# Two quantizers recast: sign and magnitude in place of a shifted peel in stage P, and one ScalarE pass over two lanes in stage Q2

## The chip, the cores and the metric

The kernel runs on one Trainium2 chip, on 8 cores at once. Every core does the same program on its own element of the batch (8 sequences of 2048 tokens of width 2048), and the cores exchange nothing. The metric is the device time of the slowest core in microseconds; lower is better.

## The reference

One layer: a small selective scan with a residual and a layer norm, then a feed-forward block in which activations are quantized to 8 bits and weights to three values, again with residual and layer norm. The parts that matter here are the two activation quantizations:

```python
def _act_quant(x):
    scale = QB / jnp.maximum(jnp.max(jnp.abs(x), axis=-1, keepdims=True), EPS)   # QB = 127
    q = jnp.clip(jnp.round(x * scale), -QB - 1, QB) / scale
    return x + jax.lax.stop_gradient(q - x)

def _bitlinear(x, w):
    return jnp.einsum('bsd,od->bso', _act_quant(x), _weight_quant(w))

h = x * jax.lax.rsqrt(jnp.mean(x * x, axis=-1, keepdims=True) + EPS) * w_norm
gv = _bitlinear(h, w_gv)                       # first quantization: h, 2048 wide
value, gate = jnp.split(gv, 2, axis=-1)
u = value * jax.nn.silu(gate)
out = _bitlinear(u, w_out)                     # second quantization: u, 8192 wide
return residual + out
```

## The kernel before

All activations are kept transposed: features on the 128 partitions, tokens on the free axis. The 2048 tokens are worked in NTS = 4 slices of TS = 512. A feature width of 2048 is DC = 16 blocks of 128, the hidden width of 8192 is HC = 64 blocks. A core goes through these stages in order:

1. The scan, and the mean magnitudes of the weights (about the first 780 us).
2. Stage P, the loop at line 577. For each token slice: output projection of the scan, residual, layer norm, RMS norm, the row maximum, and the first quantization, whose integers go to `q1`.
3. F1, lines 986 to 1129: for 64 hidden blocks the weights are loaded and made ternary, TensorE forms value and gate, and `u` goes to DRAM (`u_sp`).
4. F15: the row maximum of `u` becomes the scales `s2b` and `c2b`.
5. Q2 and F2, lines 1233 to 1544. `emit_q2_slice(ts)` quantizes `u` for one token slice and stores the integers to `q2_sp`; `emit_f2_loads_mms(ts)` multiplies that slice with the ternary output weights in two halves of 512 matmuls (`dg` 0 and 1); `emit_f2_epilogue(ts)` does residual and layer norm. The order of emission is Q2 of slice 0, and then for each slice: its F2 loads and matmuls, Q2 of the next slice, the epilogue of this one. So the quantization of slice ts+1 runs on VectorE and ScalarE while TensorE multiplies slice ts. The last slice's F2 has no Q2 beside it.

Each engine runs its instructions in the order in which they were emitted. The helper class `SyncEng` (line 65, so that nearly every VectorE and ScalarE instruction is shown with line 80) adds to each instruction an increment of the engine's own counter, `sV` for VectorE and `sA` for ScalarE, and a wait of the same engine for it. Other engines wait for values of these counters, which the code computes ahead: Q2 counts on 20 VectorE instructions and 18 ScalarE instructions for each pair.

**The quantization of stage P** (lines 854 to 884). The scaled values lie in `hbuf`, 128x8192, worked in two halves `hh` of 128x4096. No rounding instruction is used: the fraction is peeled. For k = 0 to 7 a `tensor_scalar` compares the rest with a threshold and yields 0 or a power of two in `paby`, and a `tensor_tensor` subtracts it from the rest in `res1`. After 8 such steps (the comparison is shifted by 128, so that signs need no care), a `scalar_tensor_tensor` takes the rest from the value, and ScalarE subtracts 128 and casts to bf16 into `q1`. `paby` is the buffer of both halves, so VectorE waits for ScalarE's cast of one half before it begins the next (`pcast`). The next slice's first ScalarE block (the copies of `pwo` to `res1`, line 597) waits for `prev_q1ts`. `sgn_p` is allocated and not used here.

**The quantization in Q2** (`emit_q2_slice`). `u` is taken in units of 128x1024. Two units are a pair `p`, and each has its own lane, one half of the buffers `ub2`, `zt2`, `mq2` and `q2c`; there are NP = 16 pairs for each slice. For a pair: GpSimd's queue loads each unit of `u` in two transfers (line 1257) once VectorE has finished the same lane of the pair before (`vfin`). VectorE multiplies by `s2b`. Then 8 steps k follow: ScalarE takes the sign of the lane's rest (shifted by 0.5) into `mq2`, and VectorE adds `HYB_S[k]` times the sign to the rest in `zt2`. The two lanes are emitted alternately and each waits for its own lane only. At the end VectorE forms `ub2 - zt2`, and ScalarE casts each lane to bf16 into `q2c` and issues its store.

`mid_cb` is called by ScalarE between pairs 7 and 8 of a slice: it waits for the first half of F2's matmuls and copies 8 blocks of `pout` to `o_ts`. TensorE's second half waits for these copies by `dg1_gate`, a value of ScalarE's counter.

Of the kernel before, what the change touches and what calls it, by code (L numbers as in the profile page):

```python
# [8 lines left out]
ALU = mybir.AluOpType  # L9
AF = mybir.ActivationFunctionType  # L10
# [7 lines left out]
TS = 512  # L18
NTS = S // TS
# [67 lines left out]
def build_program(upto="F2", dbg=()):  # L87
# [28 lines left out]
    sV = Sem(st, nc, "sV")  # L116
    sA = Sem(st, nc, "sA")
# [93 lines left out]
    @blk.gpsimd  # L211
    def _(g):
        for k in range(DC):
            sLG.inc(g.dma_start(out=xbf[:, k * S:(k + 1) * S],
                                in_=xT[k * 128:(k + 1) * 128, :]), 16)
        for k in range(DC):
            sLG.inc(g.dma_start(out=wi_s[:, k * NSC:(k + 1) * NSC],
                                in_=wiT[k * 128:(k + 1) * 128, :]), 16)
        for k in range(DC):
            sLG.inc(g.dma_start(out=wg_s[:, k * NSC:(k + 1) * NSC],  # L220
                                in_=wgT[k * 128:(k + 1) * 128, :]), 16)
        sLG.inc(g.dma_start(out=wdt_s[:], in_=wdtT[:]), 16)
        for k in range(KST):
            sLG.inc(g.dma_start(out=wb_s[:, k * 128:(k + 1) * 128], in_=wbrep[k]), 16)
        for k in range(KST):
            sLG.inc(g.dma_start(out=wc_s[:, k * 128:(k + 1) * 128], in_=wcrep[k]), 16)
        sLG.inc(g.dma_start(out=wo_s[:], in_=woT[:]), 16)
# [344 lines left out]

    pA_v, pA_a, pA_m = sV.n, sA.n, sMM.n
    prev_q1ts = None
    prev_pcast = None
    prev_xadd_end = None
    for ts in range(NTS):
        abase_evac = sA.n
# [274 lines left out]

        HW = DC * TS // 2
        for hh in range(2):
            @VEC
            def _(v, ts=ts, hh=hh, tok_ln1sp=tok_ln1sp, pcast=prev_pcast):
                if hh == 0:
                    v.wait_ge(sLn1.h, tok_ln1sp)
                if pcast is not None:  # L860
                    v.wait_ge(sA.h, pcast)
                hb = hbuf[:, hh * HW:(hh + 1) * HW]
                for k in range(8):
                    v.tensor_scalar(out=paby[:],
                                    in0=(hb if k == 0 else res1[:, 0:HW]),
                                    scalar1=float(2.0 ** (7 - k)) - 128.5,
                                    scalar2=float(2.0 ** (7 - k)),
                                    op0=ALU.is_ge, op1=ALU.mult)
                    v.tensor_tensor(out=res1[:, 0:HW],
                                    in0=(hb if k == 0 else res1[:, 0:HW]),  # L870
                                    in1=paby[:], op=ALU.subtract)
                v.scalar_tensor_tensor(out=paby[:], in0=res1[:, 0:HW],
                                       scalar=-1.0, in1=hb,
                                       op0=ALU.mult, op1=ALU.add)
            tok_pq = sV.n

            @SCA
            def _(sc, ts=ts, hh=hh, tok_pq=tok_pq):
                sc.wait_ge(sV.h, tok_pq)
                sc.activation(  # L880
                    out=q1[:, ts * DC * TS + hh * HW:ts * DC * TS + (hh + 1) * HW],
                    in_=paby[:], func=AF.Copy, bias=-128.0)
            prev_pcast = sA.n
        prev_q1ts = tok_pq

    tok_q1 = sV.n
    tok_ln1_all = sLn1.n
# [345 lines left out]
    def emit_q2_slice(ts, mid_cb=None):  # L1233
        vb, ab = sV.n, sA.n

        def soff(p):
            return 8 if (mid_cb is not None and p >= NP // 2) else 0
        for u in range(HC // 2):
            pp, lane = divmod(u, 2)
            vfin[(ts, u)] = vb + 20 * pp + 19 + lane  # L1240
        sl = slice(ts * TS, (ts + 1) * TS)

        @blk.gpsimd
        def _(g, ts=ts):
            for u in range(HC // 2):
                lane = u % 2
                if ts == 0:
                    g.wait_ge(*TOK[("usp", 2 * u)])
                    g.wait_ge(*TOK[("usp", 2 * u + 1)])
                    if u < 2:  # L1250
                        for h_, v_ in BND:
                            g.wait_ge(h_, v_)
                if ts > 0 or u >= 2:
                    pu = (ts, u - 2) if u >= 2 else (ts - 1, u + HC // 2 - 2)
                    g.wait_ge(sV.h, vfin[pu])
                for half in range(2):
                    tk = rUB.inc(u, g.dma_start(
                        out=ub2[:, (2 * lane + half) * TS:(2 * lane + half + 1) * TS],
                        in_=u_sp[2 * u + half, :, ts * TS:(ts + 1) * TS]))
                ub2_toks[(ts, u)] = tk  # L1260

        @VEC
        def _(v, ts=ts, vb=vb, ab=ab, sl=sl):
            s2bc = s2b.ap()[:, sl].rearrange("p (c w) -> p c w", c=1) \
                                  .broadcast_to((128, 2, TS))
            for p in range(NP):
                for lane in range(2):
                    u = 2 * p + lane
                    v.wait_ge(*ub2_toks[(ts, u)])
                    ubv = ub2.ap()[:, lane * 2 * TS:(lane + 1) * 2 * TS] \  # L1270
                             .rearrange("p (c w) -> p c w", c=2)
                    v.tensor_tensor(out=ubv, in0=ubv, in1=s2bc, op=ALU.mult)
                for k in range(8):
                    for lane in range(2):
                        c0, c1 = lane * 2 * TS, (lane + 1) * 2 * TS
                        v.wait_ge(sA.h, ab + 18 * p + soff(p) + 2 * k + lane + 1)
                        v.scalar_tensor_tensor(
                            out=zt2[:, c0:c1],
                            in0=mq2[:, c0:c1], scalar=HYB_S[k],
                            in1=(ub2 if k == 0 else zt2)[:, c0:c1],  # L1280
                            op0=ALU.mult, op1=ALU.add)
                for lane in range(2):
                    c0, c1 = lane * 2 * TS, (lane + 1) * 2 * TS
                    v.scalar_tensor_tensor(
                        out=mq2[:, c0:c1], in0=zt2[:, c0:c1], scalar=-1.0,
                        in1=ub2[:, c0:c1], op0=ALU.mult, op1=ALU.add)
        assert sV.n == vb + 20 * NP

        @SCA
        def _(sc, ts=ts, vb=vb, ab=ab):  # L1290
            for p in range(NP):
                if mid_cb is not None and p == NP // 2:
                    mid_cb(sc)
                for k in range(8):
                    for lane in range(2):
                        c0, c1 = lane * 2 * TS, (lane + 1) * 2 * TS
                        sc.wait_ge(sV.h, vb + 20 * p
                                   + (1 + lane if k == 0 else 2 * k + 1 + lane))
                        sc.activation(out=mq2[:, c0:c1],
                                      in_=(ub2 if k == 0 else zt2)[:, c0:c1],  # L1300
                                      func=AF.Sign, bias=pbh[:])
                for lane in range(2):
                    u = 2 * p + lane
                    c0, c1 = lane * 2 * TS, (lane + 1) * 2 * TS
                    sc.wait_ge(sV.h, vfin[(ts, u)])
                    pu = ((ts, u - 2) if u >= 2
                          else (ts - 1, u + HC // 2 - 2) if ts > 0 else None)
                    if pu is not None:
                        sc.wait_ge(*st_tok[pu])
                    sc.activation(out=q2c[:, lane * 1024:(lane + 1) * 1024],  # L1310
                                  in_=mq2[:, c0:c1], func=AF.Copy, bias=-0.5)
                    st_tok[(ts, u)] = rQ2S.inc(lane, sc.dma_start(
                        out=q2_sp[ts, u // 2, :, (u % 2) * 1024:(u % 2 + 1) * 1024],
                        in_=q2c[:, lane * 1024:(lane + 1) * 1024]))
        assert sA.n == ab + 18 * NP + (8 if mid_cb is not None else 0)

    prev_next_ok = None
    prev_res2 = None
# [214 lines left out]

    emit_q2_slice(0)
    for ts in range(NTS):
        dg1_gate = sA.n + (18 * (NP // 2) + 8 if ts + 1 < NTS else 8)
        f2_m0 = emit_f2_loads_mms(ts, dg1_gate)
        if ts + 1 < NTS:
            emit_q2_slice(ts + 1, mid_cb=mk_evdg0(ts, f2_m0))
        else:  # L1540
            @SCA
            def _(sc, ts=ts, f2_m0=f2_m0, cb=mk_evdg0(ts, f2_m0)):
                cb(sc)
        emit_f2_epilogue(ts, f2_m0)
# [53 lines left out]
```

## Time and profile before

| | us |
|---|---|
| runs of the kernel | 7436.86 and 7472.57, median 7454.72 |
| the profiled execution | 7437.15 |
| its slowest core's span (core 6) | 7435.6 |
| spans of the 8 cores | 7400.2 to 7435.6 |
| mean granted TensorE clock of the cores | 0.704 to 0.707 |

The profile shows one execution on its slowest core. The span runs from the first to the last instruction. "Busy" is the time in which an engine's instructions run, and says nothing by itself of what sets the end; for that there is the chain of waits, followed back from the last instruction. An "idle before" names the wait that ended last before an instruction.

### The profile page before, as it was taken

The numbers are of one execution on the slowest core, as the hardware profiler recorded it, in microseconds if no ns is written. First come the engines' busy times: TensorE is split into PE (matmuls) and PEld (weight loads), VectorE is DVE, ScalarE is ACT, GpSimd is POOL, SyncE is SP. The second block draws the span as 40 slices with busy tenths as digits, with TensorE's granted clock in tenths as the row PEclk, the third lists the DMA queues.
The fourth block names the chain that finished last, engine by engine and source line by source line (L and its number), as shares of the span: only waits on it lengthen the run. The fifth ranks groups of instructions, "written<-read, shape, count | busy, mean of one in ns | idle before, by whom it ended". The sixth has DMA issues, their size and how long they took to land.

```text
span 7435.6 us, 49096 instructions; the slowest of 8 cores (7400.2 to 7435.6 us)
## 1 busy us (share of the span) xinstructions
PE 3246.6 (44%) x13138; PEld 1323.8 (18%) x13138; DVE 4194.4 (56%) x3313; ACT 3052.1 (41%) x2962; POOL 350.1 (5%) x663
## 2 busy tenths in 40 slices
PE   2200202111067777877777775000560714436086
PEld 0000000000023333333333332000220202112032
DVE  3845384665754444444444445777777576567612
ACT  3520212122144444444444442666565465456511
POOL 2011000000000000000000000000000000000000
PEclk8555555555588888888888887555885857668587
DMA  8998201001033333333333331112443415334233
GB/s 196 323 337 257 82 4 42 23 23 36 7 122 122 113 128 125 119 121 120 128 122 122 116 125 51 62 60 76 136 139 110 139 55 178 93 108 140 98 125 113
DMA packets 217459, 853.69 MB, mean 115 GB/s; under 512 B 34656, under 2 KB 34656, under 8 KB 159840
## 3 DMA queue, kind: packets, MB, share of 16 engines
q1 hardware_dynamic: 83376, 436.26, 17.4%
q0 software_dynamic: 78512, 313.60, 13.6%
q10 hardware_dynamic: 55296, 100.69, 4.0%
q8 instruction: 108, 1.77, 0.1%
q14 instruction: 167, 1.37, 0.1%
HBM read 694.24 MB, written 167.77 MB: 116 GB/s over the span
## 4 chain that ended last, share of the span: by engine, by line
DVE 50%; ACT 20%; DMA 12%; issue 7%; PE 6%; POOL 2%; ACTq 2%; DVEq 1%; POOLq 0%; SPq 0%
DVE zt L80 17%; DMA ub<-u_sp 5%; DVE res L80 5%; ACT wqt L80 3%; ACT wqs L80 3%; DMA wmean<-wgvt 3%; PE pout L1372 3%; DVE paby L80 2%; DVE sg_t L80 2%; DVE u_r L80 2%; DVE gc_t L80 2%; DVE Mx L80 2%; ACT gc_t L80 2%; ACT sg_t L80 2%; DVE qwv L80 2%
## 5 line engine op out<-in xcount | busy, mean ns | idle before, releaser
L1372 PE MATMUL pout<-q_r,qo_r 128*128 128x512 bf16 x4096 | 915.1, 386 | 1114.6 <-DMA qo_r<-qo_sp 587.0
L1098 PE MATMUL pvg<-q,qwv 128*128 128x512 bf16 x4096 | 1057.6, 417 | 710.6 <-DVE u_r L80 552.7
L80 DVE SCALAR_TENSOR_TENSOR zt<-mq,zt 128x1024 f32<-128x1024 f32 x896 | 1097.6, 1225 | 159.9 <-DVE zt L80 157.9
L80 ACT ACTIVATE mq<-zt,pbh 128x1024 f32<-128x1024 f32 x896 | 1028.9, 1148 | 227.8 <-DVE zt L80 224.0
L1103 PE MATMUL pvg<-q,qwg 128*128 128x512 bf16 x4096 | 925.8, 379 | 0.0
L80 ACT ACT_TABLE_LOAD x81 | 103.9, 1283 | 1702.4 <-DVE paby L80 499.7
L1372 PEld LDWEIGHTS pout<-q_r,qo_r 128*128 128x128 bf16 x4096 | 403.7, 99 | 1630.2 <-issue 1171.0
L1098 PEld LDWEIGHTS pvg<-q,qwv 128*128 128x128 bf16 x4096 | 427.8, 106 | 1309.9 <-issue 917.1
L1103 PEld LDWEIGHTS pvg<-q,qwg 128*128 128x128 bf16 x4096 | 400.8, 98 | 483.3
L80 DVE TENSOR_TENSOR ub<-ub,s2b 128x1024 f32<-128x1024 f32 x128 | 156.8, 1225 | 433.6 <-DMA ub<-u_sp 432.5
L80 ACT ACTIVATE sg_t<-gc_t 128x512 f32<-128x512 f32 x256 | 161.1, 629 | 552.3 <-DVE gc_t L80 552.3
L80 DVE SCALAR_TENSOR_TENSOR qo_t<-woqt,woqs 128x1024 bf16<-128x1024 f32 x128 | 156.8, 1225 | 362.7 <-DMA qo_sp<-qo_t 220.0
L80 ACT ACTIVATE gc_t<-u_r 128x512 f32<-128x512 f32 x256 | 161.1, 629 | 467.1 <-DVE u_r L80 467.1
L80 DVE TENSOR_REDUCE accW<-wmean 128x1 f32<-128x2048 f32 (+1 forms) x128 | 224.4, 1753 | 206.1 <-DMA wmean<-wgvt 136.6
L80 ACT ACTIVATE wqt<-wld,sgv 128x2048 f32<-128x2048 f32 x128 | 256.3, 2002 | 177.2 <-DVE qwv L80 163.9
L1472 PE MATMUL pout<-o_ts,onesc 128*1 128x512 f32 x128 | 64.3, 667 | 568.5 <-DVE o_ts L80 568.5
L80 ACT ACTIVATE mq<-ub,pbh 128x1024 f32<-128x1024 f32 x128 | 147.0, 1148 | 378.2 <-DVE ub L80 377.0
L80 DVE SCALAR_TENSOR_TENSOR qwg<-wqt,wqs 128x2048 bf16<-128x2048 f32 x64 | 146.7, 2292 | 275.0 <-ACT wqs L80 275.0
L80 ACT ACTIVATE wabs<-wmean 128x2048 f32<-128x2048 f32 (+1 forms) x128 | 189.9, 1483 | 270.9 <-DMA wmean<-woutT 195.5
L80 DVE TENSOR_TENSOR sg_t<-sg_t,c1b 128x512 f32<-128x512 f32 x256 | 177.2, 692 | 213.4 <-ACT sg_t L80 213.4
L80 DVE TENSOR_TENSOR Mx<-Mx,gc_t 128x512 f32<-128x512 f32 x256 | 177.2, 692 | 211.9 <-ACT gc_t L80 211.9
L80 ACT ACTIVATE wqs<-wld,sgv 128x2048 bf16<-128x2048 f32 x128 | 256.2, 2002 | 11.8
(150 smaller groups left out, 3621.7 us busy)
## 6 DMA issues: line engine op xcount, KB each, us to landing
wld<-wgvt SPq DMA_DIRECT2D x128, 1024.0 KB, 4.9
qo_r<-qo_sp SPq DMA_DIRECT2D x128, 1024.0 KB, 5.6
wmean<-wgvt SPq DMA_DIRECT2D x64, 1024.0 KB, 7.3
wmean<-wgvt POOLq DMA_DIRECT2D x64, 1024.0 KB, 11.2
wo_r<-woutT POOLq DMA_DIRECT2D x128, 512.0 KB, 4.6
u_sp<-u_r POOLq DMA_DIRECT2D x64, 1024.0 KB, 4.5
ub<-u_sp POOLq DMA_DIRECT2D x256, 256.0 KB, 5.5
wmean<-woutT SPq DMA_DIRECT2D x64, 512.0 KB, 12.6
```

What stands on the lines that cost most here:

```text
L80: r = f(*a, **kw)
L1098: t.matmul(pvg[:, 2 * q * TS:(2 * q + 1) * TS], qwv[:, r * 2048 + k * 128:r * 2048 + (k + 1) * 128], q1[:, (ts * DC + k) * TS:(ts * DC + k ...
L1103: last = t.matmul(pvg[:, (2 * q + 1) * TS:(2 * q + 2) * TS], qwg[:, r * 2048 + k * 128:r * 2048 + (k + 1) * 128], q1[:, (ts * DC + k) * TS ...
L1372: last = t.matmul(pout[:, d * TS:(d + 1) * TS], qo_r[:, base + d * 128:base + (d + 1) * 128], rhs, start=(j == 0), stop=(j == HC - 1))
L1472: sMM.inc(t.matmul(pout[0:1, 0:TS], onesc[:], o_ts[:, d * TS:(d + 1) * TS], start=(d == 0), stop=(d == DC - 1)))
```

## The change

In stage P each half is now done by sign and magnitude. ScalarE first takes `Sign` and `Abs` of the half of `hbuf` into `sgn_p` (bf16) and `paby`. VectorE waits for both, runs `emit_peel` (line 53), which has 7 levels of a `tensor_scalar` and a `tensor_tensor`, multiplies the rest by the sign, and subtracts it from `hbuf` straight into `q1`. The cast on ScalarE is gone. ScalarE's block of the second half waits for all of VectorE's first half.

In Q2 each step k has one ScalarE `Sign` of 128x2048 over both lanes in place of two of 128x1024. It waits until both lanes have done the step before, and both lanes of VectorE wait for it. The cast is one instruction as well, after both lanes' last VectorE instruction; the two stores follow it. The values of the counters are adapted: 9 ScalarE instructions for each pair in place of 18.

```diff
         for hh in range(2):
+            @SCA
+            def _(sc, hh=hh, tok_y1=tok_y1):
+                sc.wait_ge(sV.h, tok_y1 if hh == 0 else sV.n)
+                sc.activation(out=sgn_p[:], in_=hbuf[:, hh * HW:(hh + 1) * HW],
+                              func=AF.Sign)
+                sc.activation(out=paby[:], in_=hbuf[:, hh * HW:(hh + 1) * HW],
+                                     func=AF.Abs)
+            tok_absgn = sA.n
             @VEC
-            def _(v, ts=ts, hh=hh, tok_ln1sp=tok_ln1sp, pcast=prev_pcast):
+            def _(v, ts=ts, hh=hh, tok_absgn=tok_absgn, tok_ln1sp=tok_ln1sp):
+                v.wait_ge(sA.h, tok_absgn)
                 if hh == 0:
                     v.wait_ge(sLn1.h, tok_ln1sp)
-                if pcast is not None:
-                    v.wait_ge(sA.h, pcast)
-                ... (8 steps of tensor_scalar and tensor_tensor, scalar_tensor_tensor)
-            @SCA
-            def _(sc, ts=ts, hh=hh, tok_pq=tok_pq):
-                ... (activation Copy of paby, bias -128, into q1)
+                emit_peel(v, paby[:], res1[:, 0:HW])
+                v.tensor_mul(out=res1[:, 0:HW], in0=paby[:], in1=sgn_p[:])
+                v.tensor_tensor(
                     out=q1[:, ts * DC * TS + hh * HW:ts * DC * TS + (hh + 1) * HW],
-                    in_=paby[:], func=AF.Copy, bias=-128.0)
+                    in0=hbuf[:, hh * HW:(hh + 1) * HW], in1=res1[:, 0:HW],
+                    op=ALU.subtract)
```

```diff
                 for k in range(8):
                     for lane in range(2):
                         c0, c1 = lane * 2 * TS, (lane + 1) * 2 * TS
-                        v.wait_ge(sA.h, ab + 18 * p + soff(p) + 2 * k + lane + 1)
+                        v.wait_ge(sA.h, ab + 9 * p + soff(p) + k + 1)
                         v.scalar_tensor_tensor(out=zt2[:, c0:c1], ...
...
                 for k in range(8):
-                    for lane in range(2):
-                        c0, c1 = lane * 2 * TS, (lane + 1) * 2 * TS
-                        sc.wait_ge(sV.h, vb + 20 * p
-                                   + (1 + lane if k == 0 else 2 * k + 1 + lane))
-                        sc.activation(out=mq2[:, c0:c1],
-                                      in_=(ub2 if k == 0 else zt2)[:, c0:c1],
-                                      func=AF.Sign, bias=pbh[:])
-                for lane in range(2):
-                    ... (wait for vfin of the lane and for the store two units back)
-                    sc.activation(out=q2c[:, lane * 1024:(lane + 1) * 1024],
-                                  in_=mq2[:, c0:c1], func=AF.Copy, bias=-0.5)
+                    sc.wait_ge(sV.h, vb + 20 * p + (2 if k == 0 else 2 * k + 2))
+                    sc.activation(out=mq2[:, 0:4 * TS],
+                                  in_=(ub2 if k == 0 else zt2)[:, 0:4 * TS],
+                                  func=AF.Sign, bias=pbh[:])
+                sc.wait_ge(sV.h, vfin[(ts, 2 * p + 1)])
+                ... (wait for the stores of both units of the pair before)
+                sc.activation(out=q2c[:, 0:2048],
+                              in_=mq2[:, 0:4 * TS], func=AF.Copy, bias=-0.5)
+                for u in (2 * p, 2 * p + 1):
+                    lane = u % 2
                     st_tok[(ts, u)] = rQ2S.inc(lane, sc.dma_start(...
```

## Rows read from the trace of the kernel before

**Rows 1.** The page, part 4: shares of the chain that ended last, by engine.

```profile
DVE 50%; ACT 20%; DMA 12%; issue 7%; PE 6%; POOL 2%; ACTq 2%; DVEq 1%; POOLq 0%; SPq 0%
```

**Rows 2.** The same chain from 4640 us to the end, shares by engine and tile.

```profile
by line: DVE zt L80 44.9%; DMA ub<-u_sp 14.1%; issue 8.1%; PE pout L1372 7.7%; DVE o_ts L80 4.4%; DVE mq L80 2.8%; POOL ub L1257 2.8%; DVE ub L80 2.7%; PE pout L1472 2.3%; ACT sqb L80 1.3%; ACT o_ts L80 1.2%; ACTq L1531 1.0%; DVE scr L80 0.
```

**Rows 3.** Groups by shape: count, busy us, mean ns, idle before, releasers.

```profile
L80 DVE SCALAR_TENSOR_TENSOR zt<-mq,zt 128x1024 f32<-128x1024 f32 x896 | 1097.6, 1225 | 159.9 <-DVE zt L80 157.9 <-ACT mq L80 1.9
L80 ACT ACTIVATE mq<-zt,pbh 128x1024 f32<-128x1024 f32 x896 | 1028.9, 1148 | 227.8 <-DVE zt L80 224.0
L80 ACT ACTIVATE wqt<-wld,sgv 128x2048 f32<-128x2048 f32 x128 | 256.3, 2002 | 177.2 <-DVE qwv L80 163.9 <-ACT woqs L80 13.3
L80 ACT ACTIVATE wqs<-wld,sgv 128x2048 bf16<-128x2048 f32 x128 | 256.2, 2002 | 11.8
L80 ACT ACTIVATE wabs<-wmean 128x2048 f32<-128x2048 f32 x64 | 122.2, 1910 | 74.7 <-DMA wmean<-wgvt 74.4
```

**Rows 4.** Timeline of VectorE, Q2: start us, length us, [idle before, releaser].

```profile
4653.14 1.22 DVE L80 TENSOR_TENSOR ub<-ub,s2b 128x1024 f32<-128x1024 f32 x1 [0.87 <-DMA ub<-u_sp]
4654.90 1.23 DVE L80 SCALAR_TENSOR_TENSOR zt<-mq,ub 128x1024 f32<-128x1024 f32 x1 [0.53 <-ACT mq L80]
...
4688.10 1.23 DVE L80 SCALAR_TENSOR_TENSOR zt<-mq,ub 128x1024 f32<-128x1024 f32 x1 [0.17 <-DVE ub L80]
...
4710.40 2.55 DVE L80 SCALAR_TENSOR_TENSOR mq<-zt,ub 128x1024 f32<-128x1024 f32 x2
4718.26 1.22 DVE L80 TENSOR_TENSOR ub<-ub,s2b 128x1024 f32<-128x1024 f32 x1 [5.31 <-DMA ub<-u_sp]
4720.11 1.23 DVE L80 TENSOR_TENSOR ub<-ub,s2b 128x1024 f32<-128x1024 f32 x1 [0.62 <-DMA ub<-u_sp]
4721.51 1.23 DVE L80 SCALAR_TENSOR_TENSOR zt<-mq,ub 128x1024 f32<-128x1024 f32 x1 [0.17 <-DVE ub L80]
```

**Rows 5.** Timeline of ScalarE, the same pairs, and slice 1's mid point.

```profile
4653.65 2.44 ACT L80 ACTIVATE mq<-ub,pbh 128x1024 f32<-128x1024 f32 x2
4656.24 1.15 ACT L80 ACTIVATE mq<-zt,pbh 128x1024 f32<-128x1024 f32 x1
...
4711.77 1.06 ACT L80 ACTIVATE q2c<-mq 128x1024 bf16<-128x1024 f32 x1 [3.03 <-DVE mq L80]
4712.90 0.33 ACTq L1312 DMA_DIRECT2D q_sp<-q2c  x1
...
5456.00 5.29 ACT L80 COPY o_ts<-pout 128x512 f32<-128x512 f32 x8 [0.50 <-ACT q2c L80]
```

**Rows 6.** Timeline of GpSimd's queue: the second lane's loads, pairs 0 and 2.

```profile
4648.04 1.06 POOL L1257 DMA_DIRECT2D ub<-u_sp  x2 [0.45 <-issue]
...
4713.48 1.06 POOL L1257 DMA_DIRECT2D ub<-u_sp  x2 [0.27 <-issue]
```

**Rows 7.** VectorE's waits (us, times, longest): slice 0, then slices 1 to 3.

```profile
DVE ub L80 <- DMA ub<-u_sp: 115.7, 32, 26.5
...
DVE ub L80 <- DMA ub<-u_sp: 316.8, 90, 10.2
```

**Rows 8.** Timeline of TensorE: the first matmul of F2's second half, slice 0.

```profile
5461.70 36.15 PE L1372 MATMUL pout<-q_r,qo_r 128*128 128x512 bf16 x160 [149.18 <-ACT o_ts L80]
```

**Rows 9.** Timeline of stage P, slice 0, quantization: VectorE, then ScalarE.

```profile
983.60 2.29 DVE L80 TENSOR_SCALAR paby<-res 128x4096 f32<-128x4096 f32 x1
...
1032.11 4.43 DVE L80 SCALAR_TENSOR_TENSOR paby<-res,hbuf 128x4096 f32<-128x4096 f32 x1
1041.63 2.29 DVE L80 TENSOR_SCALAR paby<-hbuf 128x4096 f32<-128x4096 f32 x1 [5.09 <-ACT q L80]
...
1097.06 4.42 DVE L80 SCALAR_TENSOR_TENSOR paby<-res,hbuf 128x4096 f32<-128x4096 f32 x1
...
1037.91 3.62 ACT L80 ACTIVATE q<-paby 128x4096 bf16<-128x4096 f32 x1
...
1106.66 1.28 ACT L80 ACT_TABLE_LOAD   x1 [0.19 <-ACT q L80]
```

More of the change, by code:

```diff
@@ L574, in build_program @@
     prev_q1ts = None
-    prev_pcast = None
     prev_xadd_end = None
@@ L855, in build_program @@
         for hh in range(2):
-            @VEC
-            def _(v, ts=ts, hh=hh, tok_ln1sp=tok_ln1sp, pcast=prev_pcast):
+            @SCA
[6 more added lines that the diff above has]
+            tok_absgn = sA.n
+            @VEC
+            def _(v, ts=ts, hh=hh, tok_absgn=tok_absgn, tok_ln1sp=tok_ln1sp):
+                v.wait_ge(sA.h, tok_absgn)
                 if hh == 0:
                     v.wait_ge(sLn1.h, tok_ln1sp)
-                if pcast is not None:
-                    v.wait_ge(sA.h, pcast)
[L862 to L875, printed above, removed]
-            @SCA
-            def _(sc, ts=ts, hh=hh, tok_pq=tok_pq):
-                sc.wait_ge(sV.h, tok_pq)
-                sc.activation(
+                emit_peel(v, paby[:], res1[:, 0:HW])
+                v.tensor_mul(out=res1[:, 0:HW], in0=paby[:], in1=sgn_p[:])
+                v.tensor_tensor(
                     out=q1[:, ts * DC * TS + hh * HW:ts * DC * TS + (hh + 1) * HW],
-                    in_=paby[:], func=AF.Copy, bias=-128.0)
-            prev_pcast = sA.n
-        prev_q1ts = tok_pq
+                    in0=hbuf[:, hh * HW:(hh + 1) * HW], in1=res1[:, 0:HW],
+                    op=ALU.subtract)
+            tok_q1ts = sV.n
+        prev_q1ts = tok_q1ts
     tok_q1 = sV.n
@@ L1294, in _ @@
                 for k in range(8):
-                    for lane in range(2):
-                        c0, c1 = lane * 2 * TS, (lane + 1) * 2 * TS
-                        sc.wait_ge(sV.h, vb + 20 * p
-                                   + (1 + lane if k == 0 else 2 * k + 1 + lane))
-                        sc.activation(out=mq2[:, c0:c1],
-                                      in_=(ub2 if k == 0 else zt2)[:, c0:c1],
-                                      func=AF.Sign, bias=pbh[:])
-                for lane in range(2):
-                    u = 2 * p + lane
-                    c0, c1 = lane * 2 * TS, (lane + 1) * 2 * TS
-                    sc.wait_ge(sV.h, vfin[(ts, u)])
+                    sc.wait_ge(sV.h, vb + 20 * p + (2 if k == 0 else 2 * k + 2))
[4 more added lines that the diff above has]
+                for u in (2 * p, 2 * p + 1):
                     pu = ((ts, u - 2) if u >= 2
@@ L1309, in _ @@
                         sc.wait_ge(*st_tok[pu])
-                    sc.activation(out=q2c[:, lane * 1024:(lane + 1) * 1024],
-                                  in_=mq2[:, c0:c1], func=AF.Copy, bias=-0.5)
+                sc.activation(out=q2c[:, 0:2048],
+                              in_=mq2[:, 0:4 * TS], func=AF.Copy, bias=-0.5)
+                for u in (2 * p, 2 * p + 1):
+                    lane = u % 2
                     st_tok[(ts, u)] = rQ2S.inc(lane, sc.dma_start(
@@ L1314, in _ @@
                         in_=q2c[:, lane * 1024:(lane + 1) * 1024]))
-        assert sA.n == ab + 18 * NP + (8 if mid_cb is not None else 0)
+        assert sA.n == ab + 9 * NP + (8 if mid_cb is not None else 0)
     prev_next_ok = None
@@ L1535, in build_program @@
     for ts in range(NTS):
-        dg1_gate = sA.n + (18 * (NP // 2) + 8 if ts + 1 < NTS else 8)
+        dg1_gate = sA.n + (9 * (NP // 2) + 8 if ts + 1 < NTS else 8)
         f2_m0 = emit_f2_loads_mms(ts, dg1_gate)
```

## The prediction

> **What bounds the kernel now.** I began with the chain that ended last. VectorE holds 50% of it, ScalarE 20%, TensorE 6% [rows 1]: TensorE, though busiest in matmuls, is not what sets the end. Next I cut the chain to the last part, from 4640 us, where the change to Q2 lies. `zt` on VectorE is 44.9% of it [rows 2]. The stretch is 2796 us, so that is 1255 us. There are 1024 `zt` instructions of 1.225 us [rows 3] (896 with `zt` as input, 128 more of the same length at k = 0, as the ones of 1.23 us in rows 4), 1254 us in all. So every one of them lies on the chain, and no stretch of Q2 is hidden behind TensorE. That is the first thing to see, since an average of busy time would suggest room.
>
> Then the inside of one pair, on VectorE's and ScalarE's timelines. From the first `zt` at 4688.10 to the first `mq` at 4710.40 there are 16 `zt` in 22.30 us, one each 1.395 us [rows 4]: 1.225 us of work and 0.17 us in which VectorE waits for itself. ScalarE's sign takes 1.148 us [rows 3] and runs for one lane while VectorE works on the other: the first `zt` starts at 4654.90 while ScalarE is in its second sign until 4656.09 [rows 4, 5]. A step k of both lanes costs 2.79 us, VectorE's rate, and ScalarE's 2.30 us are hidden. The whole pair: from 4688.10 to 4721.51 is 33.41 us, of which 1.33 + 1.225 are the last VectorE work and the rest is a gap for the next load.
>
> Last, the gap. The first lane's `mq` ends at 4711.62, its next load is awaited and `ub` of the second lane ends at 4721.34: 9.72 us [rows 4]. TensorE's second half of F2 waits 149.18 us for ScalarE's copies [rows 8], so it has much slack in each half of a slice.
>
> **Q2: the overlap of the lanes goes.** The new Sign starts only when both lanes have ended a step, and both lanes wait for it. A step becomes a sum, with nothing of either engine beside the other:
> - one Sign of 128x2048. The trace has `wqt` (Abs) and `wqs` (Sign) at this width and with a pointer operand: 2.00 us [rows 3];
> - the hop to VectorE: the first sign ends at 4653.65 + 1.15 = 4654.80, `zt` starts at 4654.90 [rows 4, 5], 0.10 us;
> - two `zt`: 1.225 + 0.17 + 1.225 = 2.62 us. The 0.17 stays, as the second still waits for its own engine;
> - the hop back: a `zt` ends at 4656.13 and ScalarE starts at 4656.24 [rows 4, 5], 0.10 us.
>
> That is 4.82 us for a step. Work of a pair from the end of `ub` to the end of the first `mq`: before 0.17 + 22.30 + 1.225 = 23.70 us; after 0.10 + 8 x 4.82 - 0.10 + 0.10 + 1.225 = 39.9 us. A pair grows by 16.2 us, and 64 pairs by 1037 us. VectorE's own count and length of instructions don't change; it stands idle for 2.2 us in every step.
>
> **Q2: cast and stores.** One cast of 2048 is priced at 1.91 us by the plain activation `wabs` [rows 3]. It starts 0.15 us after the second `mq`, which is 1.33 us behind the first, so it ends 3.4 us after the first `mq`, and the stores go out from 3.5 us on. All this lies in the gap of 9.72 us and costs nothing; at the mid point the 8 copies of `pout` (5.29 us in all, between the cast and the next sign [rows 5]) bring ScalarE to 9.7 us, still just inside. At the end of slices 0+1, 2 and 3, where the epilogue follows the cast, it is on the path: 0.9 us more, three times, 3 us.
>
> The later stores change something else. Before, the first store is issued at 4712.90, ahead of the second lane's loads at 4713.48 [rows 5, 6]. Now both stores follow all four loads. What a load is worth without a store before it is seen in pair 0: second transfer of the second lane issued at 4648.57, `ub` starts at 4653.14, 4.6 us; in pair 2 it is 4714.01 to 4720.11, 6.1 us [rows 4, 6]. So the gap could shrink by between 0 and 1.5 us. Since the stores now come behind the loads but still meet their end, I take 0.8 us; with 60 pairs that have such a gap, 48 us gained (bounds 0 and 90).
>
> Slices 1 to 3 share the DMA engines with F2's weight loads. Waiting for `ub` is 316.8 us there in 45 such gaps, 7.0 each, against (115.7 - 26.5) / 15 = 5.9 in slice 0 [rows 7]: 49 us of contention. F2's loads stay as long as they are while pairs take 1.5 times as long, so fewer gaps fall among them, a third less: 16 us gained (0 to 49).
>
> **Stage P.** VectorE for each half: 7 levels are 1032.11 - 983.60 = 48.51 us, so a level is 6.93 [rows 9]. Before there are 8 levels and one pass of 4.43; now 7 levels and two passes of 4.43 (one input or the output in bf16 leaves this kind of pass as it is: I take the same price). Per half -6.93 + 4.53 = -2.4 us, per slice -4.8.
>
> ScalarE: before, 5.09 us are exposed between the halves [rows 9], and after the second half VectorE ends at 1101.48 and the next slice's first copy is ready behind the table load at 1107.94: 6.46 us. Now each half begins with hop 0.1, table load 1.28 (each ScalarE block begins with one), Sign 3.62 and Abs 3.62 (the price of `q` at 4096, rows 9), and two gaps of 0.1: 8.8 us, and the next slice's copies follow VectorE by 1.4. So 17.6 + 1.4 - 11.6 = +7.4 us, together +2.6 for each slice, 10 us for four. Nothing covers this stage: its neighbours wait in a chain. The number of table loads stays; Abs and Sign follow each other in F1 with no gap that would hold one: 11.8 us idle before 128 `wqs` [rows 3].
>
> **The sum**, against the profiled execution's 7437: 7437 + 1037 + 3 - 48 - 16 + 10 = 8423, say 8420 us. The median of the runs shown is 18 us above the profiled execution, within the range. The final F2 and the epilogues keep their length; TensorE idles longer before each half, but it has 149 us of slack there.
>
> **Rivals.**
> - *The overlap survives* (not slower). Were VectorE's first lane able to start during the wide Sign, a step would stay at VectorE's 2.79 us and the time would be 7437 + 10 = about 7450. For this speaks that ScalarE's work gets smaller, 2.00 us in place of 2.30. Against it: one instruction adds to the counter once, at its end, and both lanes wait for it. It decides if a step falls below 2.79 + 149/512 = 3.08 us; 4.82 is far off. Chance 0.02.
> - *The wide instruction pays* (faster). If the steps followed ScalarE, 512 steps would save 0.29 us and 64 casts 0.2: 163 us, 7284 in all with stage P. Against it is rows 4: `zt` waits for VectorE, not for ScalarE (157.9 of 159.9 us, rows 3). Chance 0.01. The Trainium skill (ScalarE: Activation LUTs, What ACT_TABLE_LOAD costs) has the rule behind it, that an ACTIVATE with a pointer operand costs about 280 ns plus 0.833 ns for each column: merging two saves one fixed part. The trace agrees, 2 x 1.148 against 2.002.
> - *Only slice 0 pays.* If the Q2 of slices 1 to 3 had TensorE as its limit, a quarter of the 1037 would stay: 7437 + 260 + 10 = about 7710. Against it is the chain [rows 2] and the 149 us of slack [rows 8]. Chance 0.03.
> - *The loads do not profit*, or the two stores, now issued together, disturb them in a new way. Without the two gains it is 8490, and with another 1.5 us for each gap 8580. For it: the stores' data still meet the second lane's loads. Chance 0.2 for 8460 to 8580.
> - *The loads profit fully*: 8420 - 42 - 33 = 8345. Chance 0.14 for under 8380.
>
> **How the numbers follow.** The forecast case has 0.60 (8380 to 8460). The range goes from the full profit to the case without one: 8345 to 8510. About 2% is what the measurement can tell from no change. All cases but the first two are slower by over 2%: 0.97; within 2%: 0.02; faster: 0.01.
>
> **What would show it.** In the changed kernel's trace: Sign of 128x2048 at 2.00 us, 512 of them, ScalarE idle 2.8 us before each; two `zt` 1.4 us apart, then 2.2 us idle with `mq` of ScalarE as releaser; a pair every 49 us; `ub` of the second lane starting 7.2 to 8.5 us after the first `mq` ends; in stage P 8.8 us of ScalarE before each half and 133 us in place of 131 from `hbuf` to the next copies. It would be wrong if the pair were shorter than 47 us, if `zt` began before the Sign ended, or if the epilogues waited for TensorE.

## The result, and the profile after

The change makes the kernel slower: 8444.8 us (median of 11 runs, 8407.50 to 8463.24) against 7444.44 us (median of 10 runs, 7426.33 to 7472.57). The ratio is 1.1331 with a 95% interval of 1.1307 to 1.1355. The forecast was 8420, with a range of 8345 to 8510.

The page of the changed kernel, its slowest core (core 2): the span, part 1 (busy us, share, instructions) and part 4 (shares of the chain that ended last, by engine).

```profile
span 8461.7 us, 47113 instructions; the slowest of 8 cores (8376.6 to 8461.7 us)
PE 3342.8 (40%) x12882; PEld 1352.0 (16%) x13138; DVE 4176.2 (49%) x3305; ACT 2916.7 (34%) x2394; POOL 350.1 (4%) x663
DVE 45%; ACT 30%; DMA 10%; issue 6%; PE 6%; ACTq 1%; POOL 1%; DVEq 1%; POOLq 0%; SPq 0%
```

Part 1 of the page before:

```profile
PE 3246.6 (44%) x13138; PEld 1323.8 (18%) x13138; DVE 4194.4 (56%) x3313; ACT 3052.1 (41%) x2962; POOL 350.1 (5%) x663
```

ScalarE (ACT) has fewer instructions, 2394 against 2962, and fewer busy microseconds, and yet its share of the chain went from 20% [rows 1] to 30%. The chain from 4640 us to the end says where:

```profile
by line: DVE zt L80 33.1%; ACT mq L80 26.9%; DMA ub<-u_sp 8.8%; PE pout L1361 6.9%; issue 6.0%; DVE o_ts L80 3.2%; DVE ub L80 2.6%; DVE mq L80 2.3%; PE pout L1461 1.7%; POOL ub L1249 1.6%; ACT sqb L80 0.9%; ACT o_ts L80 0.9%; DVE scr L80 0.
```

`mq` on ScalarE, the signs, is not among the shares that [rows 2] list for before; it was 17 us, 0.6%. Now it is 26.9% of 3822 us, 1028 us. `zt` is still all there (33.1%, 1265 us). The groups by shape (count, busy us, mean ns, idle before and its releasers):

```profile
L80 DVE SCALAR_TENSOR_TENSOR zt<-mq,zt 128x1024 f32<-128x1024 f32 x896 | 1097.7, 1225 | 1066.1 <-ACT mq L80 986.2 <-DVE zt L80 79.9
L80 ACT ACTIVATE mq<-zt,pbh 128x2048 f32<-128x2048 f32 x448 | 896.6, 2001 | 1267.6 <-DVE zt L80 1267.6
L80 ACT ACTIVATE q2c<-mq 128x2048 bf16<-128x2048 f32 x64 | 122.2, 1909 | 358.4 <-DVE mq L80 358.4
```

VectorE's instructions are as many and as long as in [rows 3]. What changed is the idle time ahead of them, 159.9 us before and 1066.1 now, and who ends it: ScalarE in place of VectorE itself. Two steps on the timelines (start us, length us, [idle before, releaser]), first VectorE, then ScalarE at the head of the pair:

```profile
4697.50 2.55 DVE L80 SCALAR_TENSOR_TENSOR mq<-zt,ub 128x1024 f32<-128x1024 f32 x2
4703.55 1.22 DVE L80 TENSOR_TENSOR ub<-ub,s2b 128x1024 f32<-128x1024 f32 x1 [3.50 <-DMA ub<-u_sp]
4705.79 1.23 DVE L80 TENSOR_TENSOR ub<-ub,s2b 128x1024 f32<-128x1024 f32 x1 [1.02 <-DMA ub<-u_sp]
4709.21 1.23 DVE L80 SCALAR_TENSOR_TENSOR zt<-mq,ub 128x1024 f32<-128x1024 f32 x1 [2.20 <-ACT mq L80]
4710.61 1.22 DVE L80 SCALAR_TENSOR_TENSOR zt<-mq,ub 128x1024 f32<-128x1024 f32 x1 [0.17 <-DVE zt L80]
4714.03 1.23 DVE L80 SCALAR_TENSOR_TENSOR zt<-mq,zt 128x1024 f32<-128x1024 f32 x1 [2.20 <-ACT mq L80]
```

```profile
4700.14 1.91 ACT L80 ACTIVATE q2c<-mq 128x2048 bf16<-128x2048 f32 x1 [5.48 <-DVE mq L80]
4702.13 0.81 ACTq L1301 DMA_DIRECT2D q_sp<-q2c  x2
4707.11 2.00 ACT L80 ACTIVATE mq<-ub,pbh 128x2048 f32<-128x2048 f32 x1 [5.06 <-DVE ub L80]
4711.93 2.00 ACT L80 ACTIVATE mq<-zt,pbh 128x2048 f32<-128x2048 f32 x1 [2.82 <-DVE zt L80]
```

From 4709.21 to 4714.03 a step is 4.82 us: two `zt`, then 2.20 us in which VectorE stands while ScalarE makes the sign (2.00 and two hops of 0.10). In [rows 4] the same two `zt` cost 2.79 (22.30 us for 8 steps).

GpSimd's second issue of this pair's loads, to be set beside ScalarE's stores at 4702.13:

```profile
4700.59 1.06 POOL L1249 DMA_DIRECT2D ub<-u_sp  x2 [0.27 <-issue]
```

Both stores now follow all four loads; in [rows 5, 6] the first store was ahead of the second lane's loads.

Stage P, slice 0, quantization, first ScalarE, then VectorE:

```profile
973.35 3.62 ACT L80 ACTIVATE sgn_p<-hbuf 128x4096 bf16<-128x4096 f32 x1
977.06 3.62 ACT L80 ACTIVATE paby<-hbuf 128x4096 f32<-128x4096 f32 x1
1104.70 1.28 ACT L80 ACT_TABLE_LOAD   x1 [57.70 <-DVE q L80]
```

```profile
963.29 8.69 DVE L80 TENSOR_TENSOR hbuf<-hbuf,mu_b 128x8192 f32<-128x8192 f32 x1 [4.25 <-ACT mu_b L80]
980.85 2.29 DVE L80 TENSOR_SCALAR res<-paby 128x4096 f32<-128x4096 f32 x1 [8.87 <-ACT paby L80]
1029.36 4.42 DVE L80 TENSOR_TENSOR res<-paby,sgn_p 128x4096 f32<-128x4096 f32 x1
1047.11 2.29 DVE L80 TENSOR_SCALAR res<-paby 128x4096 f32<-128x4096 f32 x1 [8.80 <-ACT paby L80]
```

VectorE stands 8.8 us ahead of each half. From the end of `hbuf` (971.98) to the end of the next block's table load (1105.98) it is 134.0 us. Before, `hbuf` ended at 976.50, by the row below, and that table load at 1107.94 [rows 9], so it was 131.4.

```profile
967.81 8.69 DVE L80 TENSOR_TENSOR hbuf<-hbuf,mu_b 128x8192 f32<-128x8192 f32 x1 [4.25 <-ACT mu_b L80]
```

### The profile page after: what moved, and what is told of

The parts are those of the page before. It is cut to its first block, busy times and chain, and to the rows that moved or that the text cites. A ratio compares the mean times of both kernels' runs of the same rounds, so it can differ in the third digit from the quotient of the medians.

```text
span 8461.7 us, 47113 instructions; the slowest of 8 cores (8376.6 to 8461.7 us)
## 1 busy us (share of the span) xinstructions
PE 3342.8 (40%) x12882; PEld 1352.0 (16%) x13138; DVE 4176.2 (49%) x3305; ACT 2916.7 (34%) x2394; POOL 350.1 (4%) x663
## 3 DMA queue, kind: packets, MB, share of 16 engines
q1 hardware_dynamic: 83376, 436.26, 15.1%
## 4 chain that ended last, share of the span: by engine, by line
DVE 45%; ACT 30%; DMA 10%; issue 6%; PE 6%; ACTq 1%; POOL 1%; DVEq 1%; POOLq 0%; SPq 0%
DVE zt L80 15%; ACT mq L80 12%; DMA ub<-u_sp 4%; PE pout L1361 3%; DVE res L80 3%; ACT wqt L80 3%; ACT wqs L80 3%; DVE paby L80 3%; DMA wmean<-wgvt 3%; DVE sg_t L80 2%; DVE u_r L80 2%; DVE gc_t L80 2%; DVE Mx L80 2%; ACT gc_t L80 2%; ACT sg_t L80 2%
## 5 line engine op out<-in xcount | busy, mean ns | idle before, releaser
L1361 PE MATMUL pout<-q_r,qo_r 128*128 128x512 bf16 x4012 | 1016.7, 419 | 1709.0 <-ACT o_ts L80 876.8
L80 DVE SCALAR_TENSOR_TENSOR zt<-mq,zt 128x1024 f32<-128x1024 f32 x896 | 1097.7, 1225 | 1066.1 <-ACT mq L80 986.2
L80 ACT ACTIVATE mq<-zt,pbh 128x2048 f32<-128x2048 f32 x448 | 896.6, 2001 | 1267.6 <-DVE zt L80 1267.6
L1361 PEld LDWEIGHTS pout<-q_r,qo_r 128*128 128x128 bf16 x4096 | 430.4, 106 | 2299.5 <-issue 2119.5
L1249 POOL DMA_DIRECT2D ub<-u_sp x256 | 136.2, 537 | 3245.0 <-DVE mq L80 3151.2
```

What stands on the lines that cost most here:

```text
L80: r = f(*a, **kw)
L1249: tk = rUB.inc(u, g.dma_start(out=ub2[:, (2 * lane + half) * TS:(2 * lane + half + 1) * TS], in_=u_sp[2 * u + half, :, ts * TS:(ts + 1) * ...
L1361: last = t.matmul(pout[:, d * TS:(d + 1) * TS], qo_r[:, base + d * 128:base + (d + 1) * 128], rhs, start=(j == 0), stop=(j == HC - 1))
```

## The experiments

Where times of runs are close, the sums over Q2 say more. "Work" is from the end of the second `ub` to the end of the first `mq`, "gap" from there to the end of the next second `ub`; both are sums over the timeline of VectorE, mean of the 8 cores of the profiled execution: 64 works, and 60 gaps (those inside a slice).

| kernel | us, median | work, us | gaps, us | one gap, slice 0 |
|---|---|---|---|---|
| before | 7444.4 | 1548 | 619 | 9.58 |
| changed | 8444.8 | 2585 | 553 | 8.59 |
| e2, Q2 alone | 8407.6 | 2585 | 549 | 8.59 |
| e3, narrow signs, one barrier | 8004.9 | 2151 | 571 | 8.63 |
| e4, late stores alone | 7423.5 | 1554 | 583 | 8.62 |
| e5, wide signs, early stores | 8469.5 | 2584 | 607 | 9.55 |
| e6, all of a step wide | 8232.0 | 2413 | 553 | 8.58 |
| e7, loads a pair ahead | 7102.6 | 1583 | 249 | 4.13 |

**e1: stage P alone.** The first of the two diffs, with Q2 as before.

> The change to stage P alone; Q2 as before. Theory (steps of Q2 in series): stage P costs 2.6 us for each of 4 slices, +10 us, about 7455 against 7445. In the trace 8.8 us of ScalarE before each half's first level. Rival (stage P carries a real part of the slowdown, because the table load and two ScalarE passes stand alone): +50 us or more.

Measured: 7461.0 us against 7441.7, ratio 1.0023 (1.0003 to 1.0043), so between 2 and 32 us. In the traces, the time from ScalarE's first copy to `c1b` to the first `wqt` of F1 grows from 1112.9 to 1121.0 us (mean of 8 cores), 8.1 us, where the theory has 10. The theory holds; the rival of 50 us or more is out. The medians lie 19 us apart, and the trace puts only 8 of them in stage P; the rest lies in stages whose code is the same in both kernels.

**e2: Q2 alone.** The second diff, with stage P as before.

> The change to Q2 alone; stage P as before. Theory: nearly all of the loss, about 8435; a pair's work (from the end of the second ub to the end of the first mq) 39.9 us against 23.7, the gap between pairs 1.0 us shorter than before. Rival (stage P carries part): clearly under 8400.

Measured: 8407.6 us, ratio 1.1283 (1.1249 to 1.1317), 27 us less than expected and near the rival's bound of 8400, so the traces have to decide. The work of all pairs is 2585 us, that of the changed kernel, and stage P takes 1113.9 us by the measure of e1, that of the kernel before. Q2 holds the loss. The changed kernel's median is 37 us above e2's, more than the 7 us that stage P adds in its trace (1120.4 against 1113.9); another 12 us of the profiled execution lie behind the last `mq` (406.3 us in e2, 418.2 in the changed kernel, mean of the cores), in the final F2, on which more is said below.

**e3: what in the step costs.** e2 with two narrow signs for each step behind one wait for both lanes; each `zt` waits for its own lane's sign. The edit against e2, of ScalarE alone:

```diff
 sc.wait_ge(sV.h, vb + 20 * p + (2 if k == 0 else 2 * k + 2))
-sc.activation(out=mq2[:, 0:4 * TS], in_=(ub2 if k == 0 else zt2)[:, 0:4 * TS], ...)
+for lane in range(2):
+    sc.activation(out=mq2[:, c0:c1], in_=(ub2 if k == 0 else zt2)[:, c0:c1], ...)
```

> As e2 (stage P as before, one cast of both lanes and late stores), but each step has two Signs of 128x1024 again; the first Sign still waits for both lanes of VectorE, each zt waits for its own lane's Sign only. Theory (the step is the longest path through its instructions): Sign 1.15 + 0.10, then zt 1.225 + 0.17 + 1.225, then 0.10 back = 3.97 us a step; a pair's work 33.1 us; 8000 us in all, 435 below e2. Rival 1 (the 128x2048 form is what costs): back to about 7400. Rival 2 (VectorE waits for both signs in effect, as the barrier is what costs, whatever the width): as e2 or above, 8435 to 8600.

Measured: 8004.9 us, ratio 1.0743 (1.0707 to 1.0779), as the theory has it; both rivals are out. VectorE of e3, one step, then ScalarE's two signs ahead of its last row:

```profile
4681.93 1.23 DVE L80 SCALAR_TENSOR_TENSOR zt<-mq,zt 128x1024 f32<-128x1024 f32 x1 [1.34 <-ACT mq L80]
4683.32 1.23 DVE L80 SCALAR_TENSOR_TENSOR zt<-mq,zt 128x1024 f32<-128x1024 f32 x1 [0.17 <-DVE zt L80]
4685.90 1.23 DVE L80 SCALAR_TENSOR_TENSOR zt<-mq,zt 128x1024 f32<-128x1024 f32 x1 [1.34 <-ACT mq L80]
```

```profile
4684.65 2.39 ACT L80 ACTIVATE mq<-zt,pbh 128x1024 f32<-128x1024 f32 x2 [1.58 <-DVE zt L80]
```

A step is 3.97 us. The idle time is 1.34, one narrow sign and two hops, as the second sign, which ends at 4687.04, now runs beside the first `zt`, from 4685.90. So the loss has two parts of the same kind: of the 2.03 us a step that the change adds, 1.18 come from the wait for both lanes, and 0.85 more from the wait of both lanes for one long instruction. The wide sign by itself is not dearer (2.00 us against two of 1.15), and `zt` takes 1.23 us in both.

**e4: the stores' place, alone.** The kernel before with the cast and the stores of the changed one.

```diff
-for lane in range(2):
-    sc.wait_ge(sV.h, vfin[(ts, u)])
-    ... (wait for the store two units back)
-    sc.activation(out=q2c[:, lane * 1024:(lane + 1) * 1024], in_=mq2[:, c0:c1], ...)
-    st_tok[(ts, u)] = rQ2S.inc(lane, sc.dma_start(...))
+sc.wait_ge(sV.h, vfin[(ts, 2 * p + 1)])
+... (wait for the stores of both units of the pair before)
+sc.activation(out=q2c[:, 0:2048], in_=mq2[:, 0:4 * TS], func=AF.Copy, bias=-0.5)
+for u in (2 * p, 2 * p + 1):
+    st_tok[(ts, u)] = rQ2S.inc(lane, sc.dma_start(...))
```

> The kernel before with one edit: the two casts of a pair are one of 128x2048 after both lanes, and both stores follow it; signs and stage P as before. Theory (the shorter gap of the changed kernel comes from the stores being issued behind the loads): the gap between pairs falls by 1.1 us in 60 places, about 7380 against 7445. Rival (the shorter gap came from the longer pairs, which spread the transfers of 8 cores and of F2): gap as before, 7445 to 7450.

Measured: 7423.5 us against 7441.7, ratio 0.9959 (0.9941 to 0.9977), a gain of 17 to 44 us, half of what was expected. The mechanism is there in slice 0, where the gap falls by 0.96 us. In slices 1 to 3 it falls by 0.3 to 0.65 only (10.53, 10.54, 10.63 to 10.24, 9.89, 10.09). There F2's weight loads use the DMA too; that they are the reason is not shown. The expectation carried slice 0's figure over to all.

**e5: the reverse.** e2 with the casts and stores of the kernel before.

> As e2 (wide Sign, stage P as before), but each lane is cast by itself and its store issued at once, as in the kernel before, the first lane's ahead of the second lane's loads. Theory (the gap between pairs shrank because the stores moved behind the loads): 1.0 us more for a gap in slice 0 and 0.4 us in slices 1 to 3, as e4 took away, so 33 us more than e2, about 8440. Rival (the gap shrank because pairs are longer): gaps as in e2, 8408.

Measured: 8469.5 us against e2's 8407.6 (ratios to the kernel before 1.1372, 1.1340 to 1.1404, and 1.1283). The rival is out, but the size was missed: all gaps together are 58 us longer than in e2, where 33 were expected. The gap in slice 0 is back at 9.55, and in slices 1 to 3 it grows by 0.8 to 1.05 us, not by 0.4 (9.46, 9.11, 9.46 to 10.47, 10.16, 10.29). The head of a pair as in the changed kernel, in e5 (core 4): VectorE, then the first store and the second lane's loads:

```profile
4693.86 2.56 DVE L80 SCALAR_TENSOR_TENSOR mq<-zt,ub 128x1024 f32<-128x1024 f32 x2
4700.94 1.23 DVE L80 TENSOR_TENSOR ub<-ub,s2b 128x1024 f32<-128x1024 f32 x1 [4.53 <-DMA ub<-u_sp]
4703.51 1.23 DVE L80 TENSOR_TENSOR ub<-ub,s2b 128x1024 f32<-128x1024 f32 x1 [1.34 <-DMA ub<-u_sp]
```

```profile
4696.31 0.33 ACTq L1309 DMA_DIRECT2D q_sp<-q2c  x1
4696.95 1.07 POOL L1257 DMA_DIRECT2D ub<-u_sp  x2 [0.26 <-issue]
```

From the first `mq`'s end to the second `ub`'s start it is 8.42 us here and 7.06 in the changed kernel. e4 and e5 together give the stores' place 37 us when pairs are short and 58 when they are long. What is left between the kernel before and e5, 619 to 607, is the effect of longer pairs alone, and nearly all of it lies in slices 1 to 3.

**e6: the sum as a rule.** e2, with one `zt` of 128x2048 in place of two of 128x1024.

```diff
-for lane in range(2):
-    ...
-    v.wait_ge(sA.h, ab + 9 * p + soff(p) + k + 1)
-    v.scalar_tensor_tensor(out=zt2[:, c0:c1], in0=mq2[:, c0:c1], ...)
+v.wait_ge(sA.h, ab + 9 * p + soff(p) + k + 1)
+v.scalar_tensor_tensor(out=zt2[:, 0:4 * TS], in0=mq2[:, 0:4 * TS], ...)
```

> As e2, but VectorE's two instructions of a step are one of 128x2048 as well. Theory (a step is the sum of its instructions and two hops): 2.00 + 0.10 + 2.29 + 0.10 = 4.49 us in place of 4.82; a pair's work 37.3 us; 169 us less than e2, about 8240. Rival (the loss is in the widths and merging the rest makes it worse): at or above e2, 8408 or more. In any case far above the kernel before: width gives back only fixed parts, and the overlap stays lost.

Measured: 8232.0 us, ratio 1.1079 (1.1034 to 1.1124). VectorE of e6:

```profile
4680.48 2.29 DVE L80 SCALAR_TENSOR_TENSOR zt<-mq,zt 128x2048 f32<-128x2048 f32 x1 [2.20 <-ACT mq L80]
4684.96 2.29 DVE L80 SCALAR_TENSOR_TENSOR zt<-mq,zt 128x2048 f32<-128x2048 f32 x1 [2.20 <-ACT mq L80]
```

A step is 4.48 us, 0.34 less, and 172 us less work in all, as expected. Once a chain is in series, fewer and wider instructions pay what their fixed parts say, here less than a fifth of what the lost overlap had cost.

**e7: a version that beats both.** The kernel before, with `u` loaded a pair ahead.

```diff
-rUB = DRing(st, nc, "rUB", 2)
+rUB = DRing(st, nc, "rUB", 4)
-    pu = (ts, u - 2) if u >= 2 else (ts - 1, u + HC // 2 - 2)
+    pu = (ts, u - 4) if u >= 4 else (ts - 1, u + HC // 2 - 4)
-ub2 = f2b(nc.sbuf_tensor("ub2", [128, 4 * TS], F32))
-mq2 = f2b(nc.sbuf_tensor("mq2", [128, 4 * TS], F32))
-q2c = f2b(nc.sbuf_tensor("q2c", [128, 4 * TS], BF16))
+ub2 = f2b(nc.sbuf_tensor("ub2", [128, 8 * TS], F32))
+mq2 = f2b(nc.sbuf_tensor("mq2", [128, 4 * TS], BF16))
+q2c = ybf
... (the loads, the multiplication and the uses of ub2 take the half of the pair)
```

> The kernel before with room for two pairs of u: ub2 has 8*TS columns, the loads of a pair wait for the pair two back, with 4 semaphores in place of 2. To make room mq2 is bf16 (signs and odd multiples of 0.5 up to 127.5 are exact in it) and q2c uses the memory of ybf, which nobody reads any more. Theory (the gap between pairs is the wait for loads that start only when the pair before ends): the gap falls from 10 us to the 4.1 us of VectorE's own instructions, ScalarE's casts add 0.4 us to the work, 340 us less in 60 places, about 7100. Rival (the loads are bound by the DMA engines or F2's transfers, not by their late start): gaps of 7 us or more, 7250 to 7445.

Measured: 7102.6 us, ratio 0.9536 (0.9509 to 0.9562). The head of a pair in e7, VectorE:

```profile
4702.23 2.55 DVE L80 SCALAR_TENSOR_TENSOR mq<-zt,ub 128x1024 bf16<-128x1024 f32 x2
4704.96 1.23 DVE L80 TENSOR_TENSOR ub<-ub,s2b 128x1024 f32<-128x1024 f32 x1 [0.17 <-DVE mq L80]
4706.36 1.23 DVE L80 TENSOR_TENSOR ub<-ub,s2b 128x1024 f32<-128x1024 f32 x1 [0.17 <-DVE ub L80]
4708.03 1.23 DVE L80 SCALAR_TENSOR_TENSOR zt<-mq,ub 128x1024 f32<-128x1024 bf16 x1 [0.45 <-ACT mq L80]
```

Here no `ub` waits for a load; of all 128 only two do, 27.4 us together, 26.2 of them before one. The gap is 4.1 us in every slice, those with F2's loads beside them too, so that the contention no longer shows. The gaps give back 370 us and the work grows by 35; the runs show 336 less.

## Why the prediction was right

Point by point, in its own order.

- **Every `zt` lies on the chain, so Q2 adds its whole growth.** Right. The work grew by 1037 us (1548 to 2585, mean of the cores); the sum had 1037. Its terms were right one by one: Sign 2.00, hops 0.10 and 0.10, 2.20 us idle, 4.82 for a step, 39.9 for a pair (median of the 64). Only in the description of the pair before did it slip: of the 33.41 us, 22.30 are the steps and 2.56 the last two instructions, so "the rest" is 8.6 us and not all that is left of 33.41; no term comes from there.
- **Cast and stores.** The cast took 1.91 us as priced and lay in the gap. At the ends of slices 1 and 2 the stretch to the next Q2 grew by 1.2 and 1.7 us, against the 0.9 of the sum. At the mid point the sum set ScalarE's 9.7 us against the old gap of 9.72, though by its own next term the gap shrinks. It went to 8.6 and 8.8, and the pair behind takes 41.5 and 41.0 us in slices 1 and 2 in place of 39.9: 2.7 us that the sum had at nothing. The 0.8 us for each gap (48 us) was a choice between 0 and 1.5; e2 and e5 put it at 58 us, and the 16 us for contention at 12 (619 to 607). All gaps together, 619 to 553, are 66 us against 64. The choice leaned on pair 0, which had no store at all; slice 0 came to 1.0 us.
- **Stage P.** 2.6 us in slice 0 on the timeline, as reckoned; over all four slices 7.5 us (1112.9 to 1120.4) against 10. By the runs it is not better known than 2 to 32 us.
- **TensorE keeps its slack.** Right for the halves beside Q2: in slice 0 its second half now waits 276.55 us for ScalarE's copies, where [rows 8] has 149.18, and Q2's growth is there in full.

```profile
5837.37 38.21 PE L1361 MATMUL pout<-q_r,qo_r 128*128 128x512 bf16 x157 [276.55 <-ACT o_ts L80]
```

- **"The final F2 and the epilogues keep their length"** is the term that was off by most. For the final F2 it holds for 6 of the 8 cores. TensorE, the last half of the last slice, core 1 and then core 2:

```profile
8187.07 112.58 PE L1361 MATMUL pout<-q_r,qo_r 128*128 128x512 bf16 x512 [7.26 <-ACT o_ts L80]
8227.87 135.46 PE L1361 MATMUL pout<-q_r,qo_r 128*128 128x512 bf16 x502 [7.33 <-ACT o_ts L80]
```

On cores 2 and 3 the same 512 matmuls took 135 us in place of 112.6 (core 2's record lacks 10 of them). The granted clock goes with it. These are TensorE's last halves: core 6 of the kernel before, then cores 1 and 2 of the changed kernel, and below them two pieces of core 2's half (stretch, us, busy us and count of PE, PEld, DVE, ACT, POOL; the last three numbers are the granted clock, the DMA share and GB/s):

```profile
7225.00:7337.00 112.00, 111.58 (x509) 50.19 (x510) 0.00 (x0) 0.17 (x1) 0.00 (x0) 0.98 0.45 158
8180.00:8295.00 115.00, 107.93 (x492) 48.59 (x493) 0.00 (x0) 5.93 (x9) 0.00 (x0) 0.97 0.42 150
8228.00:8364.00 136.00, 134.44 (x502) 55.72 (x510) 0.00 (x0) 0.59 (x1) 0.00 (x0) 0.81 0.39 139
8235.00:8265.00 30.00, 29.82 (x114) 12.40 (x114) 0.00 (x0) 0.00 (x0) 0.00 (x0) 0.81 0.28 105
8325.00:8355.00 30.00, 29.82 (x114) 12.44 (x115) 0.00 (x0) 0.00 (x0) 0.00 (x0) 0.81 0.48 158
```

0.98 and 0.97 are the level of 2.4 GHz nearly throughout. 0.81 is no mixture of 2.4 and 1.2 GHz in time: it stands in each piece of 30 us, with TensorE busy in all but 0.2 of them, so the clock was held there. What TensorE did just before was much the same on cores 1 and 2, a first half of 512 matmuls and 7.3 us of waiting for ScalarE's copies. On cores 2 and 3 both halves together took some 44 us more than on the six others.

It does not come with the long pairs, as the traces of the experiments show. From the last `mq` to the end, e4, whose pairs are as short as in the kernel before, takes 452.5 and 453.8 us on cores 2 and 3 and 408 to 410 on the others; e2, e5 and e6, whose pairs are long, take 402 to 413 us on every core. What decides which cores are held at 0.81, and when, stays open.

Since the metric is the slowest of 8 cores, a lower clock on any of them shows. The median core takes 8402 us over 12 executions of the changed kernel and 7420 over 23 of the kernel before, 982 apart; the sum of the forecast had 986. The other part of the 25 us between 8420 and 8444.8 is in the start and in the slowest core: the sum began at 7437, where the median of the kernel before is 7444, and the slowest core is on average 26 us behind the median core in the kernel before (up to 51) and 33 in the changed one (up to 65).

The rivals: that the overlap survives, that the wide instruction pays and that only slice 0 pays are all refuted by the idle time ahead of the steps. VectorE waits 1154.7 us for `mq` in 512 places (longest 15.1), 2.26 each, over all four slices:

```profile
DVE zt L80 <- ACT mq L80: 1154.7, 512, 15.1
```

That the loads do not profit, which had 0.2, is refuted by the gaps, 619 to 553 us.

So the mechanism was right, and the nearness of the number is not luck in its main term. In the small terms there is some: 48 us were taken for the stores where 58 came, 16 for the contention where 12 came, 10 for stage P where 7.5 came, and these misses are smaller than what one pair of cores at a lower clock adds.

## What to carry to other kernels

Here two engines hand a value back and forth. With two independent lanes in flight a step costs what the busier engine takes (2.79 us); an instruction that spans both lanes turns the larger of the two times into their sum (4.82 us), and its saved fixed part (0.29 us of 2.30) is small against that. Before merging instructions on an engine, look at who waits on either side: idle time of ScalarE ended by `zt` meant that ScalarE's time was free and there was nothing to save. If a repeated gap is a load that starts only when the buffer before is done, look at a second buffer first: here it gained 336 us, more than any other form that was run.

## What the runs showed of the hardware

- The hop between VectorE and ScalarE by a counter was 0.10 us each way in the steps read in the changed kernel, e3 and e6, so that a step in series could be reckoned to within 0.01 us (4.82, 3.97 and 4.48 measured, 4.82, 3.97 and 4.49 reckoned).
- When the first of two stores of 256 KB was issued ahead of the last two of a pair's four loads of 256 KB, and not both stores behind all four loads, the pair's gap was 1.0 us longer in slice 0 (9.58 against 8.62 in e4, 9.55 in e5 against 8.59 in e2), though VectorE waits for the loads only.
- The last half of F2 ran at a granted clock of 0.97 on core 1 and 0.81 on core 2 of one execution, doing the same instructions, 112.6 against 135.5 us. The 0.81 was steady over the half, and wherever it held for more than 100 us of the final F2, it held on both cores of a pair: 2 and 3 in the changed kernel and e4, 4 and 5 in e3, both of these pairs in e7, 6 and 7 in e1.
